# Attention scoring on eight cores: two small layers put into one 64x64 tile shape, with their evictions dealt out by quad

## Chip, cores and metric

The kernel runs on the 8 cores of one Trainium2 chip. Every core runs the same program on its own 512 of 4096 users. The metric is the device time of the slowest core in microseconds, the median over repeated runs.

## What is computed

For each user there are 200 clicked items and one news item, all vectors of 64 numbers. A batch norm over (click, news − click, news) and three dense layers (192 to 128, 128 to 64, 64 to 1) give one attention score per click; the scores weigh the clicks, and a small head makes one number per user of the sum.

```python
emb = jnp.concatenate([user_click, news[:, None, :] - user_click, news_b], axis=-1)
h = _bn(emb, att_bn_gamma, att_bn_beta, att_bn_mean, att_bn_var)
h = jax.nn.relu(jnp.einsum('btf,fh->bth', h, att_W1) + att_b1)      # layer 1
h = jax.nn.relu(jnp.einsum('bth,hk->btk', h, att_W2) + att_b2)      # layer 2
ai = jax.nn.sigmoid(jnp.einsum('btk,ko->bto', h, att_W3) + att_b3)  # layer 3
user = jnp.sum(ai * user_click, axis=1)
# x = [user, news] -> bn -> 128x200 -> leaky relu -> 200x80 -> leaky relu -> 80x1 -> sigmoid
```

All of it is float32.

## The kernel before

**Folding.** The batch norm is folded into the weights of layer 1. What depends on the news item alone is one column `c` per user, so layer 1 is `relu(wu.T @ click + c)` with a contraction over 64.

**Tiling.** Four users are a quad (`NQ` = 128 quads a core), two quads a pair (`NP` = 64 pairs). A quad's clicks lie on 128 partitions: 64 features of two users above (h = 0) and of two other users below (h = 1), each with 2 × 200 = 400 columns (`TOK`). `first(n)` (L438) computes layer 1 of quad n with two matmuls, one for each half h: 64 rows by 128 columns of the array, 400 moving columns, into two PSUM banks. `ps_x` has four banks, so two quads fit. `second(n)` (L447) computes layer 2 with two matmuls of 128 rows by 64 columns, the output of half h in the partitions of h, into one bank; `ps_y` has two banks, one a quad. `third(n)` (L470) computes layer 3 for the pair that starts at quad n, with weights of 32 columns that put each user's scores on a lane of `ps_z`. A float32 matmul shows as two records in the profile.

**Order on TensorE.** One loop over steps m writes the order out by hand: layer 1 of quads 2m and 2m+1, layer 2 of quads 2m−2 and 2m−1, and in every second step layer 3 of two pairs. `sum_up(s)` (L494) weighs the clicks of a small block of 32 users with what GpSimd has spread out (`picked`, L320). In step 3 (`HEAD_READY`) two matmuls (L518) make a bias of the head.

**Evictions.** VectorE empties layer 1 (L620) with `max(x, −c)`, which is the relu less c; what is missing is put right through layer 2 by `g`, made once by L481 and L628. For quads under 36 it takes all 800 columns of each quad; from 36 on ScalarE takes the half h = 1 of every even quad (L348, `ACT_PHASES`) with a true relu, two activations of 200 columns. ScalarE empties all of layer 2 (L360): two activations of 200 columns a quad, bias from `g`. ScalarE also applies the sigmoid of layer 3 (L367), once a block.

**Weighing.** The users come in blocks of 128, 128, 128, 32, 32, 32, 32. For the three large ones VectorE weighs the clicks, one instruction for each of 64 features (L608, `weigh`); `sums_at`, made from `LAG`, `SHARES` and `STEP`, says after which quad's eviction which of them stand. The four small ones go over GpSimd and `sum_up`. Their clicks come in a second layout, by `load_chunk` (800 KB) and one load a small block.

**Loads.** SP issues everything in one queue. `load_unit(u)` brings four quads (800 KB) into a ring of six and waits on `l1_done`; the chunks wait on `sum_done`.

**End.** `user_columns` (L527), two layers and the last matmul (L550), for the blocks 0 to 5 first and the last one behind.

Of the kernel before, what the change touches and what calls it, by code (L numbers as in the profile page):

```python
# [62 lines left out]
def attention_head(nc, clicks_T, clicks_d, clicks_t, news_q, news_n, att_params, din_params, out, dims):  # L63
# [17 lines left out]
    X_RING, H1_RING, H2_RING, CHUNK_RING = 6, 6, 8, 4  # L81
# [17 lines left out]
    LAG, SHARES, STEP = 5, ((0, 680), (100, 900)), 300  # L99
    CHUNK_LEAD = 8  # L100
    sums_at = [[] for _ in range(NQ + 1)]
    steps_left, time_left = [], 0
    for n in range(NQ + 1):
        for s in BY_DVE:
            if n == min(NQ, FIRST[s + 1] + LAG):
                steps_left += [(s, d) for d in range(D)]
        time_left = min(time_left, 0) + [share for start, share in SHARES if n >= start][-1]
        while steps_left and (time_left > 0 or n == NQ):
            time_left -= STEP
            sums_at[n].append(steps_left.pop(0))  # L110

    chunks_after, pe_after = {}, {}
    for k in range(N_CHUNKS):
        needed = [n for n in range(NQ + 1) if (k // CHUNKS, k % CHUNKS * CHUNK_D) in sums_at[n]][0]
        chunks_after.setdefault(min(UNITS - 1, (needed - CHUNK_LEAD) // UNIT + X_RING - 1), []).append(k)
# [8 lines left out]
    ACT_PHASES = ((0, 1, 0), (36, 2, 1))  # L124
    ends = [phase[0] for phase in ACT_PHASES[1:]] + [NQ]
    act_makes = [(n - start) % period < makes for (start, period, makes), end in zip(ACT_PHASES, ends) for n in range(start, end)]

    NEG_C_STEPS = sum(makes > 0 for _, _, makes in ACT_PHASES)

    WARM = 3  # L130
    THIRD_EVERY = 2
# [5 lines left out]
    LAST_THIRD = 3 if THIRD_EVERY == 2 else 2  # L137
    thirds_at = [[] for _ in range(NP + LAST_THIRD)]
    for n in range(0, NQ, 2):
        m = n // 2 + 2  # L140
        thirds_at[m + (m + 1) % THIRD_EVERY].append(n)
    third_ends = [max(m for m in range(NP + LAST_THIRD) if any(block_of[n] == s for n in thirds_at[m])) for s in range(NB)]
    sum_up_at = {s: min(third_ends[s] + 4, NP + LAST_THIRD - 1) for s in BY_PE}
# [3 lines left out]
    with ExitStack() as ctx:  # L147
# [21 lines left out]
        picked = sb("picked", [P, len(BY_PE) * PICKS, PICKED])  # L169
# [6 lines left out]
        g = sb("g", [P, B // 2])  # L176
        pa = sb("pa", [P, ac_all])
# [40 lines left out]
        l1_done = sem("l1_done")  # L218
        h1_dve_done, h1_act_done = sem("h1_dve_done"), sem("h1_act_done")
        l2_done, h2_done = sem("l2_done"), sem("h2_done")  # L220
# [16 lines left out]

        def by_act(n):

            return act_makes[n]  # L240

        def acts(n):

            return sum(act_makes[:n + 1])
# [31 lines left out]
        def _(sp):  # L276
            def load_unit(u):

                if u >= X_RING:
                    sp.wait_ge(l1_done, 2 * UNIT * (u - X_RING + 1))  # L280
                sp.dma_start(xT[:, u % X_RING, :], clicks_T[u]).then_inc(x_loaded[u % X_RING], 16)
# [29 lines left out]
        @block.gpsimd  # L311
        def _(pool):

            pool.wait_ge(din_params_loaded, 16)
            for s in BY_PE:
                pool.wait_ge(att_done, s + 1)
                for i in range(PICKS):
                    k = pick_number(s, i)
                    wait(pool, pick_done, k)
                    nc.gpsimd.tensor_tensor(  # L320
                        picked[:, k, :].rearrange("p (t u) -> p t u", u=USERS_MM),
                        sel[USERS_MM].unsqueeze(1).to_broadcast([P, TOK_MM, USERS_MM]),
                        att_of(s)[:, i * TOK_MM:(i + 1) * TOK_MM].unsqueeze(2).to_broadcast([P, TOK_MM, USERS_MM]),
                        ALU.mult).then_inc(pick_done, 1)

        @block.scalar
        def _(act):
# [14 lines left out]
            def first_out(n):  # L342

                act.wait_ge(l1_done, 2 * n + 2)
                wait(act, l2_done, n - H1_RING + 1)
                for e in range(2):
                    at = TOK + e * T
                    ins = act.activation(h1[:, n % H1_RING, at:at + T], x_bank(n, 1)[:, e * T:(e + 1) * T],  # L348
                                         ACT.Relu, bias=c[:, QUAD * n + 2 + e:QUAD * n + 3 + e])
                ins.then_inc(h1_act_done, 1)  # L350

            def second_out(k):

                if k == 0:
                    act.wait_ge(g_done, 1)
                act.wait_ge(l2_done, k + 1)

                wait(act, l3_done, (k - H2_RING) // 2 + 1)
                for e in range(2):
                    ins = act.activation(h2[:, k % H2_RING, e * T:(e + 1) * T], ps_y[:, k % 2, e * T:(e + 1) * T],  # L360
                                         ACT.Relu, bias=g[:, 2 * k + e:2 * k + e + 1])
                ins.then_inc(h2_done, 1)

            def third_out(s):

                act.wait_ge(l3_done, FIRST[s + 1] // 2)
                act.activation(att_of(s), ps_z[:, s % 2, 0:TP[s]], ACT.Sigmoid, bias=b3c).then_inc(att_done, 1)  # L367

            for m in range(NP + LAST_THIRD):
# [6 lines left out]
                for n in (2 * m, 2 * m + 1):  # L376
                    if n < NQ and by_act(n):
                        first_out(n)
                for k in (2 * m - 2, 2 * m - 1):
                    if 0 <= k < NQ:  # L380
                        second_out(k)
# [25 lines left out]
        def _(pe):  # L407
# [14 lines left out]
            def first(n):  # L422
                if n == 0:
                    pe.wait_ge(wu_ready, 1)

                u = n // UNIT
                if u == 0:
                    pe.wait_ge(x_first[n], 16)
                elif n % UNIT == 0:
                    pe.wait_ge(x_loaded[u % X_RING], 16 * (u // X_RING + (u % X_RING > 0)))  # L430

                wait(pe, h1_dve_done, n - 1)
                if n >= 2 and by_act(n - 2):
                    pe.wait_ge(h1_act_done, acts(n - 2))
                at = (n % UNIT) * TOK
                for h in range(2):
                    lanes = slice(h * D, (h + 1) * D)
                    pe.matmul(x_bank(n, h), wu[lanes, :], xT[lanes, u % X_RING, at:at + TOK], start=True, stop=True  # L438
                              ).then_inc(l1_done, 1)

            def second(n):
                pe.wait_ge(h1_dve_done, n + 1)
                if by_act(n):
                    pe.wait_ge(h1_act_done, acts(n))
                wait(pe, h2_done, n - 1)
                for h in range(2):
                    mm = pe.matmul(ps_y[h * F2:(h + 1) * F2, n % 2, 0:TOK], w2,  # L447
                                   h1[:, n % H1_RING, h * TOK:(h + 1) * TOK], start=True, stop=True)
                mm.then_inc(l2_done, 1)

            def third(n):


                pe.wait_ge(h2_done, n + 2)
                s = block_of[n]
                if n == FIRST[s]:
# [5 lines left out]
                    if s == 1:  # L462
                        pe.wait_ge(din_ready, 2)
                users, parts, tp = BLOCK_USERS[s], PARTS[s], TP[s]
# [11 lines left out]
            first(0)  # L476

            pe.wait_ge(neg_c_done, NEG_C_STEPS)
# [5 lines left out]
            def sum_up(s):  # L484
# [4 lines left out]
                for j in range(PICKS):  # L489
                    k = pick_number(s, j)  # L490
                    pe.wait_ge(pick_done, k + 1)
                    for t in range(j * TOK_MM, (j + 1) * TOK_MM):
                        q, at = t % 4, (t % TOK_MM) * USERS_MM
                        mm = pe.matmul(sums_by_pe(s)[32 * q:32 * q + 32, :], picked[:, k, at:at + USERS_MM],  # L494
# [3 lines left out]
            for m in range(NP + LAST_THIRD):  # L498
                for n in (2 * m, 2 * m + 1):
                    if 0 < n < NQ:  # L500
                        first(n)
                if m == 1:
# [3 lines left out]
                for n in (2 * m - 2, 2 * m - 1):  # L506
                    if 0 <= n < NQ:
                        second(n)
                for n in thirds_at[m]:
                    third(n)  # L510
# [3 lines left out]
                if m == HEAD_READY:  # L514
# [4 lines left out]
                    mm.then_inc(bias_mm, 1)  # L519

# [32 lines left out]
        def _(dve):  # L553
# [38 lines left out]
            for (start, period, makes), end in zip(ACT_PHASES, ends):  # L592
                if makes:
                    dve.memset(neg_c[:, QUAD * start:QUAD * end].rearrange("p (i n h e) -> p i n h e", n=period, h=2, e=2)
                               [:, :, 0:makes, 1, :], 0.0).then_inc(neg_c_done, 1)
            dve.wait_ge(neg_c_done, NEG_C_STEPS)
# [15 lines left out]
            def sums(n):  # L612
                for s, d in sums_at[n]:
                    weigh(s, d)

            for n in range(NQ):
                hs = 1 if by_act(n) else 2
                dve.wait_ge(l1_done, 2 * n + hs)
                wait(dve, l2_done, n - H1_RING + 1)
                dve.tensor_tensor(  # L620
                    h1[:, n % H1_RING, 0:hs * TOK].rearrange("p (h e t) -> p h e t", h=hs, e=2),
                    ps_x[:, 2 * (n % 2):2 * (n % 2) + hs, 0:TOK].rearrange("p h (e t) -> p h e t", e=2),
                    neg_c[:, QUAD * n:QUAD * n + 2 * hs].rearrange("p (h e) -> p h e", e=2).unsqueeze(3)
                    .to_broadcast([P, hs, 2, T]), ALU.max).then_inc(h1_dve_done, 1)
                if n == 0:
# [3 lines left out]
                sums(n)  # L629
# [86 lines left out]
```

## Time and profile before

| | |
|---|---|
| time, median of 3 runs | 261.68 us (261.3 to 263.34) |
| profiled execution, its own time | 264.24 us |
| span of its slowest core (core 6) | 262.6 us |
| spans of all cores | 257.6 to 262.6 us |
| TensorE busy | 248.8 us, 95% |
| VectorE busy | 166.9 us, 64% |
| ScalarE busy | 135.8 us, 52% |
| read from memory | 53.33 MB |

The rows below are of core 6. The profiled run's own time is the one by the clock of the runs; its span goes from the first to the last instruction. In a timeline row the first number is the start in us from the span's start, the second the length of the merged group; PEld is TensorE's load of weights, which runs beside its matmuls.

### The profile page before, as it was taken

How to read it: one execution, taken by the hardware profiler on the slowest of the kernel's cores; microseconds unless marked ns; L12 is line 12 of the kernel's file. 1: busy time of each engine (PE TensorE's matmuls, PEld its weight loads, DVE VectorE, ACT ScalarE, POOL GpSimd, SP SyncE). 2: the span in 40 equal slices, each digit the busy share in tenths (PEclk: the TensorE clock that was granted, in tenths of full speed). 3: DMA queues.
4: the chain of work that ended last, by engine and by line, in shares of the span. 5: the costliest groups of instructions: out<-in, count | busy, mean ns of one | idle time of the engine just before them, and what ended most of it. 6: DMA issues, size and time to landing. Idle time of an engine off the chain costs nothing.

```text
span 262.6 us, 7326 instructions; the slowest of 8 cores (257.6 to 262.6 us)
## 1 busy us (share of the span) xinstructions
PE 248.8 (95%) x2376; PEld 106.7 (41%) x2376; DVE 166.9 (64%) x540; ACT 135.8 (52%) x373; POOL 12.7 (5%) x12
## 2 busy tenths in 40 slices
PE   6799899999999999999999999999999899999774
PEld 2333343443334444343334334343444344464541
DVE  2464655555557777888578777777588996932021
ACT  2115244443376666566666656666666474646222
POOL 0000000000000000000000000000003004040400
PEclk9689999999999999999999999999999999999985
DMA  6998179999989786716698777369828330000000
GB/s 141 300 334 284 80 269 316 291 322 340 345 269 353 201 278 245 280 50 231 234 338 282 256 248 251 127 245 326 284 44 360 125 127 4 2 2 6 2 2 0
DMA packets 9622, 53.80 MB, mean 205 GB/s; under 512 B 1073, under 2 KB 1713, under 8 KB 9074
## 3 DMA queue, kind: packets, MB, share of 16 engines
q1 hardware_dynamic: 9586, 53.34, 60.5%
q8 instruction: 21, 0.34, 0.6%
q14 instruction: 15, 0.12, 0.1%
HBM read 53.33 MB, written 0.00 MB: 203 GB/s over the span
## 4 chain that ended last, share of the span: by engine, by line
PE 90%; DVE 2%; issue 2%; ACT 2%; DMA 1%; ACTq 0%; DVEq 0%
PE ps_x L438 37%; PE ps_y L447 36%; PE ps_z L470 10%; PE ps_z L494 3%; DVE h L620 1%; DMA pa<-att_params 1%; PE ps_x L546 1%; PE ps_y L420 1%; PE ps_y L533 1%; PE ps_y L550 1%; PE ps_x L527 1%; ACT h L360 1%; ACT L330 0%; PE ps_y L481 0%; PE ps_z L415 0%
## 5 line engine op out<-in xcount | busy, mean ns | idle before, releaser
L620 DVE TENSOR_TENSOR h<-ps_x,neg_c 128x800 f32<-128x800 f32 (+1 forms) x128 | 105.9, 838 | 63.6 <-PE ps_x L438 62.0
L360 ACT ACTIVATE h<-ps_y,g 128x200 f32<-128x200 f32 x256 | 90.6, 423 | 75.9 <-PE ps_y L447 75.8
L438 PE MATMUL ps_x<-xT,wu 64*128 64x400 f32 x512 | 106.2, 529 | 3.0 <-DVE h L620 2.9
L447 PE MATMUL ps_y<-h,pa 128*64 128x400 f32 x512 | 100.1, 512 | 0.0
L438 PEld LDWEIGHTS ps_x<-xT,wu 64*128 64x128 f32 x512 | 45.0, 188 | 53.2 <-issue 38.8
L608 DVE SCALAR_TENSOR_TENSOR weighted<-chunk,att 128x200 f32<-128x200 f32 x192 | 63.1, 371 | 0.3 <-issue 0.3
L447 PEld LDWEIGHTS ps_y<-h,pa 128*64 128x64 f32 x512 | 31.1, 136 | 60.4 <-issue 60.3
L348 ACT ACTIVATE h<-ps_x,c 128x200 f32<-128x200 f32 x92 | 34.2, 423 | 23.9 <-PE ps_x L438 23.9
L470 PE MATMUL ps_z<-h,w_slide 128*32 128x50 f32 (+1 forms) x896 | 28.8, 265 | 0.6 <-ACT h L360 0.6
L470 PEld LDWEIGHTS ps_z<-h,w_slide 128*32 128x32 f32 x896 | 16.3, 109 | 22.6 <-issue 20.6
L320 POOL TENSOR_TENSOR picked<-pd,att 128x800 f32<-128x800 f32 x8 | 12.5, 1562 | 234.8 <-ACT att L367 234.2
L608 DVE DVE_READ_ACCUMULATOR weighted<-chunk,att 128x1 f32 x192 | 15.6, 81 | 0.0
L643 DVE SCALAR_TENSOR_TENSOR h<-h 100x480 f32<-100x480 f32 (+1 forms) x4 | 1.7, 425 | 13.1 <-ACT h L392 13.0
L494 PE MATMUL ps_z<-x_pe,picked 128*32 128x64 f32 x400 | 6.8, 220 | 0.6 <-issue 0.5
L494 PEld LDWEIGHTS ps_z<-x_pe,picked 128*32 128x32 f32 x400 | 6.1, 110 | 1.5 <-issue 1.5
L411 PE MATMUL ps_x<-h 128*128 128x512 f32 x6 | 4.4, 887 | 1.9 <-DVE wn L563 1.9
L340 ACT ACTIVATE user<-ps_z 128x64 f32<-128x64 f32 x4 | 0.9, 223 | 5.5 <-PE ps_z L494 5.5
L330 ACT ACT_TABLE_LOAD x1 | 1.3, 1283 | 4.6 <-DVE bn_v L567 4.6
L546 PE MATMUL ps_x<-h,pd 100*80 100x480 f32 (+1 forms) x8 | 3.5, 602 | 0.0
L334 ACT ACTIVATE c<-ps_y,c 128x512 f32<-128x512 f32 x1 | 0.7, 687 | 5.3 <-PE ps_y L420 5.3
L411 PEld LDWEIGHTS ps_x<-h 128*128 128x128 f32 x6 | 1.7, 304 | 3.7 <-issue 3.7
L367 ACT ACTIVATE att<-ps_z,pa 128x50 f32<-128x50 f32 (+1 forms) x7 | 2.5, 356 | 1.1 <-PE ps_z L470 0.8
(53 smaller groups left out, 29.1 us busy)
## 6 DMA issues: line engine op xcount, KB each, us to landing
xT<-clicks_T SPq DMA_DIRECT2D x31, 800.0 KB, 6.3
chunk<-clicks_d SPq DMA_DIRECT2D x24, 800.0 KB, 7.2
x_pe<-clicks_t SPq DMA_DIRECT2D x4, 1600.0 KB, 12.0
xT<-clicks_T SPq DMA_DIRECT2D x4, 200.0 KB, 5.7
pd<-din_params SPq DMA_DIRECT2D x1, 262.5 KB, 9.7
newsT<-news_q SPq DMA_DIRECT2D x1, 256.0 KB, 5.2
pa<-att_params SPq DMA_DIRECT2D x1, 234.0 KB, 3.1
catT<-news_n SPq DMA_DIRECT2D x1, 128.0 KB, 9.8
```

The source lines that it names most:

```text
L320: nc.gpsimd.tensor_tensor(picked[:, k, :].rearrange("p (t u) -> p t u", u=USERS_MM), sel[USERS_MM].unsqueeze(1).to_broadcast([P, TOK_MM, U ...
L348: ins = act.activation(h1[:, n % H1_RING, at:at + T], x_bank(n, 1)[:, e * T:(e + 1) * T], ACT.Relu, bias=c[:, QUAD * n + 2 + e:QUAD * n + ...
L360: ins = act.activation(h2[:, k % H2_RING, e * T:(e + 1) * T], ps_y[:, k % 2, e * T:(e + 1) * T], ACT.Relu, bias=g[:, 2 * k + e:2 * k + e + 1])
L411: pe.matmul(ps_x[:, 3, :], warm[:, 0:P], warm, start=True, stop=True)
L420: pe.matmul(ps_y[:, 0, :], wn[:], newsT[:], start=True, stop=True).then_inc(c_mm, 1)
L438: pe.matmul(x_bank(n, h), wu[lanes, :], xT[lanes, u % X_RING, at:at + TOK], start=True, stop=True).then_inc(l1_done, 1)
L447: mm = pe.matmul(ps_y[h * F2:(h + 1) * F2, n % 2, 0:TOK], w2, h1[:, n % H1_RING, h * TOK:(h + 1) * TOK], start=True, stop=True)
L470: mm = pe.matmul(ps_z[32 * q:32 * q + 32, s % 2, 0:tp], w3_slide[:, 30 - at:62 - at], h2[:, (n + i) % H2_RING, e * T + part * tp:e * T + ( ...
L494: mm = pe.matmul(sums_by_pe(s)[32 * q:32 * q + 32, :], picked[:, k, at:at + USERS_MM], x_pe[:, i, t * D:(t + 1) * D], start=(t < 4), stop= ...
L546: mm = pe.matmul(ps_x[0:ND2, 2 + part, at], wd2[:, h, :], d1v[:, h, at], start=(h == 0), stop=(h == 1))
L608: dve.scalar_tensor_tensor(weighted[:, d % 2, :], chunk[:, k % CHUNK_RING, at:at + T], 1.0, att_of(s), ALU.mult, ALU.mult, accum_out=user[ ...
L620: dve.tensor_tensor(h1[:, n % H1_RING, 0:hs * TOK].rearrange("p (h e t) -> p h e t", h=hs, e=2), ps_x[:, 2 * (n % 2):2 * (n % 2) + hs, 0:T ...
```

## The change

- **One shape.** `first(n, users)` computes layer 1 with tiles of 64 rows by 64 columns: four matmuls abreast (half h, half f of the outputs) where there were two. For the even quad it is called twice, for one of the two users of each half (200 columns) at a time.
- **Layer 2 over halves of K.** `second(j, step)` handles a pair. In step 0 quad i takes rows half f = i of its contraction, in step 1 the other half, accumulating in the same bank. All four 64x64 tiles work in each step. Step 1 waits on `l2_half`, which step 0 sets; the first half of layer 1 of the next even quad stands between them, the other half after. Both banks of `ps_y` are written for one pair, so step 0 waits for both evictions of the pair before. Layer 2 lags layer 1 by two steps (`L2_LAG`).
- **Layer 3** runs every four pairs (`THIRD_EVERY`), the last four pairs one at a time; `H2_RING` grows from 8 to 12.
- **Evictions by quad.** VectorE empties layer 1 of the even quad and layer 2 of the odd one, ScalarE layer 1 of the odd quad (four activations) and layer 2 of the even one (two), layer 2 first in each. VectorE's eviction of layer 2 is `max(y, −g)`; what is missing goes into the bias of the sigmoid, `bias3`. For it come `neg_g`, `g_lanes` (cleared, then 14 small copies on VectorE in step 1) and seven matmuls of one column in step 3.
- **Weighings**: 4, 4 and 5 a step for the three large blocks.
- `picked` becomes a ring of four, so GpSimd waits on `user_mm`. `l1_done` counts quads.

The core of the diff:

```diff
-    X_RING, H1_RING, H2_RING, CHUNK_RING = 6, 6, 8, 4
+    X_RING, H1_RING, H2_RING, CHUNK_RING, PICK_RING = 6, 6, 12, 4, 4
-    LAG, SHARES, STEP = 5, ((0, 680), (100, 900)), 300
+    L2_LAG = 2
+    THIRD_EVERY = 4
+    STEPS_M = NP + L2_LAG + 1
+    thirds_at = [[] for _ in range(STEPS_M)]
+    for j in range(NP):
+        if j < NP - THIRD_EVERY:
+            m = (j // THIRD_EVERY + 1) * THIRD_EVERY + L2_LAG
+        else:
+            m = j + L2_LAG + 1
+        thirds_at[m].append(j)
+    STEPS_A_PAIR = (4, 4, 5)
...
             def first_out(m):      # ScalarE
+                n = 2 * m + 1
+                act.wait_ge(l1_done, n + 1)
+                wait(act, l2_done, 2 * (m - H1_RING // 2) + 2)
+                for h in range(2):
...
+                if 0 <= m - L2_LAG < NP:
+                    second_out(m - L2_LAG)
+                if m < NP:
+                    first_out(m)
...
+            def first(n, users):
...
+                    wait(pe, h1_act_done if n % 2 else h1_dve_done, n // 2)
+                cols = slice(users[0] * T, (users[-1] + 1) * T)
                 for h in range(2):
                     lanes = slice(h * D, (h + 1) * D)
+                    for f in (slice(0, F2), slice(F2, F1)):
+                        mm = pe.matmul(x_bank(n, h)[f, cols], wu[lanes, f],
+                                       xT[lanes, u % X_RING, at + cols.start:at + cols.stop], start=True, stop=True)
+            def second(j, step):
+                if step == 0:
+                    pe.wait_ge(h1_dve_done, j + 1)
+                    pe.wait_ge(h1_act_done, j + 1)
+                    wait(pe, h2_act_done, j)
+                    wait(pe, h2_dve_done, j)
+                else:
+                    pe.wait_ge(l2_half, j + 1)
+                for i in range(2):
+                    f = i if step == 0 else 1 - i
+                    rows = slice(f * F2, (f + 1) * F2)
+                    for h in range(2):
+                        mm = pe.matmul(ps_y[h * F2:(h + 1) * F2, i, 0:TOK], w2[rows, :],
+                                       h1[rows, (2 * j + i) % H1_RING, h * TOK:(h + 1) * TOK],
+                                       start=(step == 0), stop=(step == 1))
+                    if step == 1:
+                        mm.then_inc(l2_done, 1)
+                if step == 0:
+                    mm.then_inc(l2_half, 1)
...
+            for m in range(STEPS_M):
+                j = m - L2_LAG
+                if 0 <= j < NP:
+                    second(j, 0)
+                if 0 < m < NP:
+                    first(2 * m, (0,))
+                if 0 <= j < NP:
+                    second(j, 1)
+                if 0 < m < NP:
+                    first(2 * m, (1,))
+                if m < NP:
+                    first(2 * m + 1, (0, 1))
+                for j in thirds_at[m]:
+                    third(j)
...
+                    pe.wait_ge(g_lanes_done, 3)
+                    for s in range(NB):
+                        mm = pe.matmul(ps_z[:, 1, 2 + s:3 + s], g_lanes[:, s, :], w3, start=True, stop=True)
...
+            def second_out(j):     # VectorE
+                k = 2 * j + 1
+                dve.wait_ge(l2_done, 2 * j + 2)
+                wait(dve, l3_done, j - H2_RING // 2 + 1)
+                dve.tensor_tensor(
+                    h2[:, k % H2_RING, :].rearrange("p (e t) -> p e t", e=2),
+                    ps_y[:, 1, 0:TOK].rearrange("p (e t) -> p e t", e=2),
+                    neg_g[:, 2 * k:2 * k + 2].unsqueeze(2).to_broadcast([P, 2, T]), ALU.max).then_inc(h2_dve_done, 1)
```

## Rows read from the trace of the kernel before

**Rows 1.** The page: busy times of the engines, and the chain by engine

```profile
PE 248.8 (95%) x2376; PEld 106.7 (41%) x2376; DVE 166.9 (64%) x540; ACT 135.8 (52%) x373; POOL 12.7 (5%) x12
...
PE 90%; DVE 2%; issue 2%; ACT 2%; DMA 1%; ACTq 0%; DVEq 0%
```

**Rows 2.** Waits: engine and line, for whom; us in total, times, longest

```profile
PE ps_x L438 <- DVE h L620: 2.9, 4, 1.3
```

**Rows 3.** Timeline, 120 to 128 us: two steps, one with layer 3

```profile
120.24 1.61 PE L438 MATMUL ps_x<-xT,wu 64*128 64x400 f32 x8
...
121.35 0.57 DVE L620 TENSOR_TENSOR h<-ps_x,neg_c 128x400 f32<-128x400 f32 x1 [0.42 <-PE ps_x L438]
121.37 0.74 ACT L348 ACTIVATE h<-ps_x,c 128x200 f32<-128x200 f32 x2 [0.15 <-PE ps_x L438]
...
121.79 1.56 PE L447 MATMUL ps_y<-h,pa 128*64 128x400 f32 x8
121.85 0.36 DVE L608 SCALAR_TENSOR_TENSOR weighted<-chunk,att 128x200 f32<-128x200 f32 x1
...
122.17 0.14 PEld L447 LDWEIGHTS ps_y<-h,pa 128*64 128x64 f32 x2 [0.19 <-issue]
...
122.84 1.42 ACT L360 ACTIVATE h<-ps_y,g 128x200 f32<-128x200 f32 x4 [0.72 <-PE ps_y L447]
...
123.28 0.89 PE L470 MATMUL ps_z<-h,w_slide 128*32 128x200 f32 x16
123.32 0.36 DVE L608 SCALAR_TENSOR_TENSOR weighted<-chunk,att 128x200 f32<-128x200 f32 x1
...
123.60 0.36 DVE L608 SCALAR_TENSOR_TENSOR weighted<-chunk,att 128x200 f32<-128x200 f32 x1
...
124.10 1.61 PE L438 MATMUL ps_x<-xT,wu 64*128 64x400 f32 x8
...
127.14 1.28 PE L438 MATMUL ps_x<-xT,wu 64*128 64x400 f32 x6
```

**Rows 4.** Timeline of TensorE, 123.05 to 123.2 us: layer 2's last pass

```profile
122.84 0.51 PE L447 MATMUL ps_y<-h,pa 128*64 128x400 f32 x2
```

**Rows 5.** Timeline, 200 to 213 us: GpSimd's picks, a late eviction, TensorE behind it

```profile
200.85 3.26 POOL L320 TENSOR_TENSOR picked<-pd,att 128x800 f32<-128x800 f32 x2 [200.15 <-ACT att L367]
...
202.56 1.77 DVE L608 SCALAR_TENSOR_TENSOR weighted<-chunk,att 128x200 f32<-128x200 f32 x1
...
204.55 0.98 DVE L620 TENSOR_TENSOR h<-ps_x,neg_c 128x800 f32<-128x800 f32 x1
...
205.65 0.33 PEld L438 LDWEIGHTS ps_x<-xT,wu 64*128 64x128 f32 x4 [1.92 <-issue]
205.68 0.94 PE L438 MATMUL ps_x<-xT,wu 64*128 64x400 f32 x4 [1.30 <-DVE h L620]
```

**Rows 6.** Groups by line and shape: a clearing of 512 columns (mean 485 ns)

```profile
L562 DVE MEMSET h<- 128x512 f32 x1 | 0.5, 485 | 1.2 <-PEq L651 1.2
```

**Rows 7.** Timeline, 4 to 36 us: two small copies; step 3's end and step 4

```profile
4.66 0.33 DVE L571 COPY w_slide<-pa 64x1 f32<-64x1 f32 x2 [0.17 <-DVE bn_v L567]
...
26.13 0.51 PE L518 MATMUL ps_z<-bn_b,pd 128*100 128x1 f32 x4
...
26.57 0.94 PE L438 MATMUL ps_x<-xT,wu 64*128 64x400 f32 x4
...
29.06 1.56 PE L447 MATMUL ps_y<-h,pa 128*64 128x400 f32 x8
```

**Rows 8.** Timeline, 228 to 263 us: the second visit of L494, step 63, first L527

```profile
232.06 1.65 PE L494 MATMUL ps_z<-x_pe,picked 128*32 128x64 f32 x100
...
236.97 1.61 PE L438 MATMUL ps_x<-xT,wu 64*128 64x400 f32 x8
...
246.12 1.16 PE L527 MATMUL ps_x<-pd,user 128*64 128x128 f32 x12 [0.47 <-ACT user L340]
```

## What the change should do to the time

> **What bounds the kernel now.** I read the chain of waits first: nine tenths of it is TensorE [rows 1]. The page's busy shares say why nothing else could be: VectorE works 64% of the span. The waits agree: TensorE waited for evictions of layer 1 four times, 2.9 us in all [rows 2]. So a layer's matmuls run one after another, and the question is what sets the length of a step (one pair of quads).
>
> The timeline answers it. A step without layer 3 takes 127.14 − 124.10 = 3.04 us, one with layer 3 (two pairs of it) 124.10 − 120.24 = 3.86 us [rows 3]. Inside, a pass over 400 columns takes (122.84 − 122.17)/2 = 0.335 us [rows 3, 4], and there are eight in a step (two passes, two layers, two quads): 2.68 us. The rest lies where the tile shape changes. Layer 2 begins at 121.79, its second pass at 122.17, 0.05 later than a pass lasts: a load of 64 columns that nothing covers. Its last pass starts at 122.84 and layer 3 only at 123.28: 0.10 more than a pass. Layer 1's 1.55 is four passes and 0.21, layer 2's 1.49 four passes and 0.15, layer 3's 0.82 four passes of about 0.17 and 0.14. So a step pays about 0.35 us for changes of shape.
>
> **The change, part by part.** *One shape.* Layers 1 and 2 in 64x64 tiles: the same eight passes, four matmuls abreast where there were two. Four abreast at one pass per pass time is what layer 3 does now (16 records in 0.82 us), in another shape. Splitting layer 1 of the even quad in two adds some 0.02. TensorE alone would need 2.70 us. *Layer 3 every four pairs* is one visit of 8 × 0.17 + 0.03 + 0.11, with 0.10 to leave layer 1 and 0.05 for the first load after: 1.65. With it a step takes 4.35. Four steps: 3 × 2.70 + 4.35 = 12.45 us for TensorE, against 2 × 3.04 + 2 × 3.86 = 13.80 now.
>
> *The evictions.* Work per step stays that of the later stages now: VectorE one of 800 columns and one of 400, ScalarE six of 200. What changes is what waits for them. Layer 2 of a pair now writes both of its banks at once, so its first step waits for both evictions of the pair before, and layer 1 of the even quad waits for VectorE, which empties layer 2 first. I follow this from X, the start of the even quad's first half of layer 1:
>
> - second step of layer 2 starts at X + 0.34, its last pass at X + 0.675; a record ends 0.50 after its pass starts and the evicting engine starts 0.17 later (122.17 + 0.50, ScalarE at 122.84 [rows 3]): evictions start at X + 1.345;
> - VectorE: 400 columns, 0.50 to the next start (121.35 to 121.85), then 800 columns, 0.98 [rows 5]: done at X + 2.83. From that to TensorE's load is 0.12, to its matmul 0.15 (205.53 to 205.65 and 205.68 [rows 5]), and 0.05 of load is bare after a stall: X + 3.03;
> - ScalarE: two of 200, 0.74 [rows 3], done at X + 2.085. Two waits stand in a row before layer 2; a release costs 0.15 up to the matmul, and the wait behind it between nothing and another 0.12. I take 0.10, as a wait is an instruction of its own: layer 2 at X + 2.335, and 0.05 + 0.67 later the next even quad: X + 3.055.
>
> *The wait between layer 2's steps.* First step's last pass starts 0.41 after its start, its record ends at 0.91, load and matmul at 1.06, bare load 1.11, where 0.05 + 0.67 + 0.34 = 1.06 is due: 0.04 late. From below it costs nothing; from above 0.16, were the release another 0.12 slower. I take 0.04 as it follows from the nearest rows. A step without layer 3 then takes 3.10 us; one with it 4.39, since the visit gives the evictions 1.65 us more than they need. So the saved changes of shape turn into waits in three steps of four. VectorE has room: 0.50 + 0.98 + 5 weighings of 0.28 [rows 3] is 2.9. ScalarE needs 2.2.
>
> The Trainium skill (TensorEngine Tiling (Array Packing), Performance Considerations) says that tiling speeds up TensorE and not the emptying of PSUM. Read as a question of throughput, its rule leaves this kernel to TensorE, as 2.9 and 2.2 us of eviction work are hardly over 2.70; that is the first rival below. The trace's latencies give the loop above, and I go by them.
>
> *Start.* VectorE gets a negation, a clearing of 896 columns and 14 small copies. The clearing is 0.85 (0.49 for 512 columns), a copy 0.17 at most (0.33 for two [rows 6, 7]), less where they follow each other; I take 2.9 us together (3.2 at most), behind the third quad's eviction (about 17.4 us). They hold the first eviction of layer 2 by about 0.3 us, as it comes later anyway with the lag of two. TensorE gets seven matmuls of one column, 1.9 us, from 0.44 for two with 100 weight columns (26.13 to 26.57 [rows 7]). Step 4 then starts at about 26.6 us. Now it starts at 26.57, but its layer 2 is at 29.06, 0.95 later than the usual 1.54 after [rows 7]: in effect 27.5.
>
> *Middle.* 59 steps lie from step 4 to step 63. Now: 30 × 3.04 + 29 × 3.86 = 203.1, and 27.5 + 203.1 is 6.4 short of the 236.97 at which step 63 starts [rows 8]. Of that 3.4 are two visits of L494 (1.65 and a change of shape each [rows 8]), 1.3 a wait for VectorE, and 1.7 the smaller matmuls of layer 3 and what I can't place. After: 44 × 3.10 + 15 × 4.39 = 202.3. L494 and the rest stay at 5.1. The wait for VectorE grows: GpSimd's picks (from 200.85 [rows 5]) hold a weighing for 1.77 us instead of 0.36, and layer 1 is 1.30 late [rows 5]. Two such visits meet weighings, with no slack left in the loop: 2.6. Step 63 starts at 26.6 + 202.3 + 5.1 + 2.6 = 236.6.
>
> *End.* From step 63 to the first matmul of L527 is 9.15 us now [rows 8]. After: step 63 with layer 3 of one pair 3.3; first step of layer 2, the wait without cover, second step: 1.7; eviction of this before the last pair may start, 0.33 + 0.74 + 0.37, of which layer 3 covers part: to 6.3; last pair 1.8; layer 3, L494, layer 3 with its shape changes: 2.8; together 10.9, so 1.8 more. The end after it (16.5 us) is unchanged.
>
> *DMA* is as now: SP's loads wait for the same quads, chunks are asked for four steps ahead (12.4 us) as now (13.8), and no load was waited for. The new waits of GpSimd on L494 and of the larger h2 ring are met steps earlier.
>
> Sum: 236.6 + 10.9 + 16.5 = 264.0 against the profiled span of 262.6: +1.4. That run took 264.24 us by the clock that gave the median of 261.68 (the profile adds some 1%), so I put the difference on the median: 261.7 + 1.4 = 263.1 us.
>
> **Rivals.** (1) *TensorE stays the bound*: evictions hide after all, a step takes 2.74. 44 × 0.36 = 15.8 us less: 247.3. For it speaks that neither evicting engine would be full in most steps (VectorE 2.6 of 3.1 us with four weighings, ScalarE 2.2); against it each latency of the loop, which is in the rows. A loop shorter by only 0.15 gives 256.5. 0.24 together.
> (2) *The wait between layer 2's steps costs 0.16 and more.* The time is over 1% slower from 0.06 on; at 0.16 it is 59 × 0.12 = 7.1 us more: 270.2, slower. For it: that wait has a half quad as its only cover, and four loads and matmuls follow it; against it: issue runs at 1.65 us for 100 records [rows 8]. 0.16.
> (3) *The change doesn't do what it says*: 0.10 and 0.05 are lost at each boundary of weights and not of shape. Every boundary in this trace is both. Two lie on the loop (0.30) and four in a step of layer 3 (0.6): 44 × 0.30 + 15 × 0.6 = 22: 285.3. The Trainium skill (TensorEngine Tiling (Array Packing), Key Properties) says that a change of mode drains and one of tile alone doesn't, which no row here shows. 0.06. Four 64x64 tiles that run two abreast would give far over 350 us; 0.03.
>
> **How the numbers follow.** The forecast's own case has 0.51; its range is 258 to 268, from the bounds of the waits (0 to 0.08 between layer 2's steps, 0 to 0.12 for the second wait in a row) and ±1.5 for start and end. 1% (2.6 us) is about what a measurement of this kernel can tell from none. Under 259.1: all of (1) and 0.07 of the forecast: 0.31. Over 264.3: (2), (3) and 0.11 of it: 0.36. Between: 0.33. The range that should hold eight in ten, 254 to 270.5, takes in (2) and the nearer half of (1).
>
> **What would show it.** Right: passes of the two layers 0.335 us apart with no 0.10 between the layers; TensorE waiting some 0.3 us in three steps of four, for ScalarE before layer 2 or VectorE before layer 1; no wait after layer 3; steps of 3.10 and 4.39 us; L527 about 10.9 us after step 63. Wrong: steps near 2.74 (1), a wait before layer 2's second step (2), gaps at each change of weights (3), or a start that comes well off 26.6 us.

## The result, and the profile after

| | before | after |
|---|---|---|
| median | 261.49 us (261.25 to 263.34) | 272.84 us (272.52 to 273.09) |
| ratio of the runs | | 1.040, interval 1.038 to 1.043 |
| spans of the cores | 257.6 to 262.6 us | 264.1 to 271.3 us |
| blocks of code loaded (q8) | 21 | 33 |

The changed kernel is 4.0% slower: 11.4 us, where 1.4 was forecast. The page of core 1, its slowest: engines, code loads, chain, longest groups. It answers to [rows 1].

```profile
PE 247.7 (91%) x3918; PEld 129.0 (48%) x3918; DVE 160.0 (59%) x557; ACT 147.4 (54%) x409; POOL 12.7 (5%) x12
...
q8 instruction: 33, 0.54, 0.8%
...
PE 88%; issue 6%; ACT 2%; DVE 1%; DMA 1%; ACTq 0%; DVEq 0%
...
L458 PE MATMUL ps_y<-h,pa 64*64 64x400 f32 x1024 | 118.2, 515 | 8.1 <-issue 2.2
L439 PE MATMUL ps_x<-xT,wu 64*64 64x200 f32 (+1 forms) x1528 | 120.2, 398 | 1.3 <-issue 0.9
```

Layer 1 has 1528 matmul records where it had 512, layer 2 1024 where it had 512. In the chain, "issue", time in which an engine waited for nothing that the profile shows, went from 2% to 6%: from some 5 to some 16 us.

**The steps came out as forecast.** The timeline of the same stretch, which answers to [rows 3]: layer 2's first step (L458), half of layer 1 (L439), second step, the rest of layer 1.

```profile
127.46 0.90 PE L458 MATMUL ps_y<-h,pa 64*64 64x400 f32 x8
...
128.16 0.57 PE L439 MATMUL ps_x<-xT,wu 64*64 64x200 f32 x8
...
128.54 0.89 PE L458 MATMUL ps_y<-h,pa 64*64 64x400 f32 x8
...
129.24 1.21 PE L439 MATMUL ps_x<-xT,wu 64*64 64x200 f32 x16
...
129.57 0.74 ACT L360 ACTIVATE h<-ps_y,g 128x200 f32<-128x200 f32 x2 [0.66 <-PE ps_y L458]
129.66 0.57 DVE L655 TENSOR_TENSOR h<-ps_y,neg_g 128x400 f32<-128x400 f32 x1 [0.49 <-PE ps_y L458]
130.15 0.98 DVE L644 TENSOR_TENSOR h<-ps_x,neg_c 128x800 f32<-128x800 f32 x1
130.54 0.24 PEld L458 LDWEIGHTS ps_y<-h,pa 64*64 64x64 f32 x8 [0.79 <-issue]
130.57 0.90 PE L458 MATMUL ps_y<-h,pa 64*64 64x400 f32 x8
...
131.24 0.24 PEld L439 LDWEIGHTS ps_x<-xT,wu 64*64 64x64 f32 x8 [0.47 <-issue]
131.27 0.57 PE L439 MATMUL ps_x<-xT,wu 64*64 64x200 f32 x8
```

A step is 130.57 − 127.46 = 3.11 us (forecast 3.10). ScalarE ends at 130.31, layer 2 starts 0.26 later (0.25: a release and a wait behind it). VectorE ends at 131.13, layer 1 starts at 131.27, and from one such start to the next are 3.11 us. The second step of layer 2 starts 0.38 after layer 1's half, 0.04 more than the 0.34 of its passes. A step with layer 3 runs from 119.79 to 124.20: 4.41 (forecast 4.39).

**The loss lies between the steps.** TensorE stops in the middle of a group, for nothing that the semaphores show. Two places of core 1:

```profile
54.11 0.90 PE L458 MATMUL ps_y<-h,pa 64*64 64x400 f32 x7
56.48 0.55 PE L458 MATMUL ps_y<-h,pa 64*64 64x400 f32 x1 [1.48 <-issue]
```

```profile
65.40 0.53 PE L487 MATMUL ps_z<-h,w_slide 128*32 128x200 f32 x4
...
66.97 1.55 PE L487 MATMUL ps_z<-h,w_slide 128*32 128x200 f32 x28 [1.03 <-issue]
```

The first cuts seven records of a group of eight from the eighth. I numbered TensorE's instructions through the trace (a float32 matmul is four: two loads of weights, two matmuls) and noted where the gaps lie and when the last block of code landed, by the 16,384-byte packets of q8:

| gap from (us) | length | instruction | mod 256 | block landed |
|---|---|---|---|---|
| 55.0 | 1.47 | 1212 | 188 | 55.0 |
| 65.9 | 1.03 | 1467 | 187 | 65.4 |
| 134.9 | 0.74 | 3515 | 187 | 134.2 |
| 208.8 | 0.34 | 5819 | 187 | 207.8 |
| 220.8 | 1.06 | 6332 | 188 | 220.4 |
| 226.3 | 1.36 | 6587 | 187 | 226.2 |
| 255.7 | 0.82 | 8123 | 187 | 255.3 |

These are all its idle stretches of 0.3 us and more with no releaser behind the start. All lie at the same place of a block of 256 instructions (16 KB), and TensorE goes on 1.3 to 1.5 us after the block lands. It waits for its own program: that reading is what the experiments test. More is lost than the idle time shown: step 12, with the gap of 1.48 us in it, takes 5.26 us (54.11 to 59.38) where its neighbours take 3.11; with less data traffic (`a_less_dma` below) the same step takes 3.26. The kernel before has 5377 TensorE instructions, the changed one 8500. The Trainium skill (Runtime: NRT & Kernel Launch, Instruction fetch mechanics) says that code comes in 16 KiB blocks of 256 instructions, fetched while the current one runs; both agree with this trace. It also calls the cost of crossing into the next block mostly hidden. In the kernel before it is, up to one stop of 0.51 us near its end on cores 2 and 6; in this one it isn't, and the measurement decides.

By stage, from layer 2's first step in step 4 and in step 63 (slowest cores, us):

| | until step 4 | step 4 to 63 | from step 63 |
|---|---|---|---|
| forecast | 26.6 | 210.0 | 27.4 |
| after, core 1 | 26.5 | 218.2 | 26.6 |

Of the 218.2, 44 × 3.11 + 15 × 4.41 = 203.0 are steps. The gaps of 0.3 us and more at block boundaries are 6.0 in this stage; summed over the whole kernel they are 6.8 us on core 1 and 4.0 to 8.7 on the eight cores.

**The granted clock adds to it on other cores.** On five of the eight cores (not on core 1) TensorE runs 3.4 us at 1.2 GHz instead of 2.4 somewhere between 24.5 and 32.2 us, behind the new matmuls of one column in step 3; in the kernel before no core does so there. On core 3, step 4 takes 28.06 − 23.63 = 4.43 us instead of 3.11:

```profile
23.63 0.90 PE L458 MATMUL ps_y<-h,pa 64*64 64x400 f32 x8
24.35 0.79 PE L439 MATMUL ps_x<-xT,wu 64*64 64x200 f32 x8
24.90 1.57 PE L458 MATMUL ps_y<-h,pa 64*64 64x400 f32 x8
...
28.06 0.85 PE L458 MATMUL ps_y<-h,pa 64*64 64x400 f32 x8
```

A late block can bring the same: on core 0 a gap of 1.71 us at a block boundary ends at 207.2 us, and the granted clock is 0.50 from 208.5 to 211.9; on core 6 a gap of 1.75 us ends at 55.2, and it is 0.50 from 55.4 to 58.8. After the others of this run it stayed at 1.00.

### The profile page after: what moved, and what is told of

It is laid out like the page before. It is cut to its first block, busy times and chain, and to the rows that moved or that the text cites. A ratio compares the mean times of both kernels' runs of the same rounds, so it can differ in the third digit from the quotient of the medians.

```text
span 271.3 us, 10415 instructions; the slowest of 8 cores (264.1 to 271.3 us)
## 1 busy us (share of the span) xinstructions
PE 247.7 (91%) x3918; PEld 129.0 (48%) x3918; DVE 160.0 (59%) x557; ACT 147.4 (54%) x409; POOL 12.7 (5%) x12
## 4 chain that ended last, share of the span: by engine, by line
PE 88%; issue 6%; ACT 2%; DVE 1%; DMA 1%; ACTq 0%; DVEq 0%
PE ps_y L458 39%; PE ps_x L439 33%; PE ps_z L487 9%; PE ps_z L511 2%; DMA pa<-att_params 1%; PE ps_y L420 1%; PE ps_y L559 1%; PE ps_x L572 1%; PE ps_z L544 1%; PE ps_x L553 1%; ACT h L347 1%; ACT L327 0%; PE ps_y L498 0%; PE ps_y L576 0%; PE ps_z L415 0%
## 5 line engine op out<-in xcount | busy, mean ns | idle before, releaser
L458 PE MATMUL ps_y<-h,pa 64*64 64x400 f32 x1024 | 118.2, 515 | 8.1 <-issue 2.2
L439 PE MATMUL ps_x<-xT,wu 64*64 64x200 f32 (+1 forms) x1528 | 120.2, 398 | 1.3 <-issue 0.9
L347 ACT ACTIVATE h<-ps_x,c 128x200 f32<-128x200 f32 x256 | 88.5, 429 | 27.4 <-PE ps_x L439 27.4
L439 PEld LDWEIGHTS ps_x<-xT,wu 64*64 64x64 f32 x1528 | 64.2, 135 | 51.2 <-issue 49.6
L360 ACT ACTIVATE h<-ps_y,g 128x200 f32<-128x200 f32 x128 | 47.8, 424 | 71.1 <-PE ps_y L458 71.1
L655 DVE TENSOR_TENSOR h<-ps_y,neg_g 128x400 f32<-128x400 f32 x64 | 36.8, 574 | 84.1 <-PE ps_y L458 84.1
L644 DVE TENSOR_TENSOR h<-ps_x,neg_c 128x800 f32<-128x800 f32 x64 | 62.8, 981 | 2.3 <-PE ps_x L439 2.0
L631 DVE SCALAR_TENSOR_TENSOR weighted<-chunk,att 128x200 f32<-128x200 f32 x192 | 58.6, 360 | 0.2 <-issue 0.2
L458 PEld LDWEIGHTS ps_y<-h,pa 64*64 64x64 f32 x1024 | 32.2, 131 | 52.7 <-issue 47.8
L317 POOL TENSOR_TENSOR picked<-pd,att 128x800 f32<-128x800 f32 x8 | 12.5, 1560 | 248.2 <-ACT att L369 247.5
L511 PE MATMUL ps_z<-x_pe,picked 128*32 128x64 f32 x400 | 7.0, 220 | 1.9 <-issue 1.9
L511 PEld LDWEIGHTS ps_z<-x_pe,picked 128*32 128x32 f32 x400 | 6.1, 110 | 4.2 <-issue 4.2
L369 ACT ACTIVATE att<-ps_z,bias 128x50 f32<-128x50 f32 (+1 forms) x7 | 2.5, 357 | 3.2 <-PE ps_z L487 3.1
```

Source lines behind the costliest of these rows:

```text
L317: nc.gpsimd.tensor_tensor(picked[:, k % PICK_RING, :].rearrange("p (t u) -> p t u", u=USERS_MM), sel[USERS_MM].unsqueeze(1).to_broadcast([ ...
L439: mm = pe.matmul(x_bank(n, h)[f, cols], wu[lanes, f], xT[lanes, u % X_RING, at + cols.start:at + cols.stop], start=True, stop=True)
L458: mm = pe.matmul(ps_y[h * F2:(h + 1) * F2, i, 0:TOK], w2[rows, :], h1[rows, (2 * j + i) % H1_RING, h * TOK:(h + 1) * TOK], start=(step == ...
L631: dve.scalar_tensor_tensor(weighted[:, d % 2, :], chunk[:, k % CHUNK_RING, at:at + T], 1.0, att_of(s), ALU.mult, ALU.mult, accum_out=user[ ...
L644: dve.tensor_tensor(h1[:, n % H1_RING, :].rearrange("p (h e t) -> p h e t", h=2, e=2), ps_x[:, 0:2, 0:TOK].rearrange("p h (e t) -> p h e t ...
L655: dve.tensor_tensor(h2[:, k % H2_RING, :].rearrange("p (e t) -> p e t", e=2), ps_y[:, 1, 0:TOK].rearrange("p (e t) -> p e t", e=2), neg_g[ ...
```

## The experiments

Theory 1: TensorE's larger program is loaded block by block (queue q8) beside the data of q1, and with much data on its way blocks come late. Theory 2: a step is set by VectorE's loop, and changes of shape cost only where TensorE is the bound. The rivals are with each run. The kernel before took 262.0 to 262.2 us beside these runs. In the diffs L511 is what L494 was.

**Less data, in both kernels** (`a_less_dma`, `b_less_dma`).

```diff
                 if k >= CHUNK_RING:
-                    sp.wait_ge(sum_done, (k - CHUNK_RING + 1) * CHUNK_D)
+                    return
                 sp.dma_start(chunk[:, k % CHUNK_RING, :], ...)
...
-                if u in pe_after:
+                if u in pe_after and pe_after[u] == BY_PE[0]:
```

> The changed kernel with less data traffic: of the 24 loads of clicks for the weighing only the first four are made (the others are left out and the weighings read the old data), and of the four loads for layer L494's successor only one; so the user sums are not the reference's. Theory 1 (code blocks of TensorE arrive late because they queue with data): the idle gaps between 50 and 140 us, which lie at every 256th instruction (1.47, 1.03 and 0.74 us on core 1, 4.8 us together on core 5), are gone, and the slowest core is 3 to 5 us earlier: about 269 us. The gaps from 200 us on (1.06 and 1.36 us on core 1), where 256 instructions last only some 4 us, stay. Rival (the gaps are a fixed price of a block, whatever else moves): the time stays within 1 us of 272.8.

> Control for the run with less data traffic: the same loads left out of the kernel before (20 of 24 loads of clicks for the weighing and three of four for L494), so the user sums are not the reference's. Theory 1 (code blocks of TensorE late behind data): the kernel before has 21 blocks where the changed one has 33 and waits for none of them in the middle, so it stays within 1 us of its 262.2. Rival (less traffic speeds any of these kernels up, for example through data that came late): 3 to 7 us faster, as the changed kernel was.

Measured: the changed kernel took 265.91 us (ratio 1.014, 1.009 to 1.019), 6.9 less than in full; the kernel before 261.79 us, ratio 1.000 (0.998 to 1.002). Of the changed kernel's gaps those at 55, 66 and 135 us are gone on every core; their sum fell from 4.0 to 8.7 us to 0.7 to 1.8 us. More fell than expected: most of those after 200 us too (core 1 is left with 0.61, 0.52 and 0.66 us at 201, 213 and 245 us, none at 221 or 226). The steps are the same 3.11 and 4.41. Both still load their 33 and 21 blocks. So the same traffic costs the one kernel 6.9 us and the other nothing, which a saving of data for its own sake can't do. Nor was it data that came late: after 20 us no engine on any core waits for a load in either kernel, with all loads in place. The 6.9 us are all that the traffic costs the changed kernel; the gaps that can be seen, a median 5.9 us before and 1.5 after, are the larger part, and what each costs beyond its idle time (some 0.5 us in step 12 above) fits the rest.

**Layer 1 alone in smaller matmuls, in the kernel before** (`b_l1_4`, `b_l1_8`, and `b_l1_8_less` with the loads left out too).

```diff
+                for cols in (slice(0, T), slice(T, TOK)):      # b_l1_4: one slice(0, TOK)
                     for h in range(2):
-                    pe.matmul(x_bank(n, h), wu[lanes, :], xT[..., at:at + TOK], ...)
+                        for f in (slice(0, F2), slice(F2, F1)):
+                            mm = pe.matmul(x_bank(n, h)[f, cols], wu[lanes, f], xT[..., at + cols.start:at + cols.stop], ...)
```

> The kernel before with layer 1 alone in 64x64 tiles, four matmuls a quad where there were two; nothing else changed. TensorE's program grows by 1024 instructions, from 5377 to 6401. Theory 1 (the number of TensorE's instructions costs time through the loading of its code): 0 to 3 us slower, with idle gaps at every 256th instruction. Rival (what was lost lies in the evictions, the lag and the end): no change, 261.5 us within 1 us, since all four tiles run abreast and the boundaries between the layers stay.

> The kernel before with layer 1 in 64x64 tiles and one user's 200 columns at a time, eight matmuls a quad where there were two; evictions, layer 2, lag and layer 3 as before. TensorE's program grows by 3072 instructions to about 8450, as in the changed kernel. Theory 1 (code loading): 4 to 9 us slower, 266 to 270 us, with gaps at every 256th instruction. Rival: within 1.5 us of 261.5, since the passes take the same time in sum.

> The kernel before with layer 1 in eight 64x64 matmuls a quad (33 blocks of code), and with the loads left out as in the two runs with less data traffic, so the user sums are not the reference's. Theory 1: the 2.9 us that the eight matmuls cost were code blocks late behind data, so most of it is gone: 261.5 to 263 us. Rival (the eight matmuls cost time by themselves): 264 to 265 us.

| | matmuls a quad | instructions, blocks | us | ratio to before |
|---|---|---|---|---|
| `b_l1_4` | 4 | 6401, 25 | 261.84 | 0.997 (0.994 to 1.001) |
| `b_l1_8` | 8 | 8449, 33 | 264.35 | 1.011 (1.005 to 1.018) |
| `b_l1_8_less` | 8 | 8449, 33 | 260.25 | 0.994 (0.991 to 0.997) |

Smaller matmuls cost nothing in themselves: with the data out of the way eight a quad are even 0.6% under the kernel before. The steps show where that comes from (`b_l1_8_less`, core 6):

```profile
122.19 1.58 PE L440 MATMUL ps_x<-xT,wu 64*64 64x200 f32 x32
...
125.20 1.58 PE L440 MATMUL ps_x<-xT,wu 64*64 64x200 f32 x32
```

A step takes 3.01 us instead of 3.04, one with layer 3 3.83 instead of 3.86: 0.03 us in each of some 60 steps. It would fit the first load of weights after a change of shape, 64 columns long instead of 128; that wasn't tried. `b_l1_4` gains as much in its steps (3.00 us) and loses it again in one late block: every core stops for 1.4 to 1.7 us in L494's successor at 214 to 217 us. So its unchanged time is a sum of two effects. With the data eight a quad cost 2.5 us (264.35 against the run of four), less than the 4 to 9 expected, and the gap looks the same (`b_l1_8`, core 5, inside layer 3 of the small blocks, L474):

```profile
199.04 0.72 PE L474 MATMUL ps_z<-h,w_slide 128*32 128x50 f32 x43
201.24 0.46 PE L474 MATMUL ps_z<-h,w_slide 128*32 128x50 f32 x21 [1.48 <-issue]
```

So 33 blocks cost the kernel before some 2 to 4 us (264.35 against 261.84 and against 260.25) and the changed one some 7. From the traces (all cores, 40 to 240 us), the time from a block's landing to the instruction at which it is needed, and from the boundary before (where the block before it is first needed) to the start of the load:

| | landing to use, median | of these under 1.65 us | boundary to load, median |
|---|---|---|---|
| before | 8.8 us | 7% | 3.0 us |
| after | 1.8 us | 44% | 4.8 us |
| `a_less_dma` | 3.3 us | 17% | 3.2 us |
| `b_l1_8` | 2.7 us | 26% | 3.8 us |
| `b_l1_8_less` | 4.0 us | 12% | 2.1 us |

No block in these was used less than 1.2 us after it landed. Why `b_l1_8` has more margin than the changed kernel with as many blocks wasn't tried. It would fit that its sequencer, which waits for little, runs further ahead of its matmuls than one that stops at a late eviction in each step.

**Layer 3 in every step** (`a_third1`), then also **layer 1 of the even quad whole** (`a_third1_whole`).

```diff
-    THIRD_EVERY = 4
+    THIRD_EVERY = 1
...
+                    first(2 * m, (0, 1))      # a_third1_whole only
-                    first(2 * m, (0,))
...
-                if 0 < m < NP:
-                    first(2 * m, (1,))
```

> The changed kernel with layer 3 in every step, for one pair, instead of every four steps for four. Theory 2 (a step without layer 3 is set by VectorE's loop, 3.11 us where TensorE needs 2.74, so a visit to layer 3 has 0.37 us of free time in it): a step takes 2.74 + 0.34 for the passes + 0.29 for the changes of shape = 3.37 us, four take 13.5 instead of 13.74: 0 to 4 us faster although TensorE changes its shape 45 times more. Rival (TensorE's own work sets the time): 45 visits at 0.29 us, 13 us slower, 286 us.

> The changed kernel with layer 3 in every step and layer 1 of the even quad whole, between the two steps of layer 2: 1024 TensorE instructions fewer (8500 to 7476, 29 blocks of code instead of 33). The loop through VectorE grows by 0.24 to about 3.35 us, still under the 3.40 of a step with layer 3. Theory 1 (what is lost beyond the steps is lost to code blocks): steps stay near 3.40 and the gaps at block boundaries shrink: 1 to 3 us faster than the 270.4 us of the run with layer 3 in every step. Rival (the loop binds): steps of 3.5 and more, 6 us slower.

`a_third1` took 270.42 us (ratio 1.032, 1.029 to 1.035): 2.4 us less than the changed kernel, with three more changes to layer 3's shape in every four steps. Its steps are 3.40 us (expected 3.37), here 124.98 − 121.58:

```profile
121.58 0.90 PE L458 MATMUL ps_y<-h,pa 64*64 64x400 f32 x8
...
124.50 0.55 PE L487 MATMUL ps_z<-h,w_slide 128*32 128x200 f32 x8
124.98 0.90 PE L458 MATMUL ps_y<-h,pa 64*64 64x400 f32 x8
```

Four steps are 13.60 us against 3 × 3.11 + 4.41 = 13.74. So theory 2 holds: fewer visits to layer 3, meant to save changes of shape, saved nothing here. The steps make 15 × 0.14 = 2.1 us of the 2.4; its gaps at boundaries are fewer too, 1.8 to 5.2 us a core. `a_third1_whole` took 267.80 us (1.023, 1.020 to 1.026), 2.6 us less again, with steps of 3.41 to 3.44, that is no shorter, and four blocks fewer, so the gain lies in the gaps. Of these, those of 0.3 us and more at block boundaries between 26 and 240 us are gone on six of the eight cores; core 5 has three (0.54, 1.05, 0.35 us at 196, 203, 216 us), core 6 one (0.50 at 204 us). This is the best of the changed family, and still 2.3% over the kernel before.

**Order of the two waits** (`a_swap`).

```diff
-                    wait(pe, h2_act_done, j)
                     wait(pe, h2_dve_done, j)
+                    wait(pe, h2_act_done, j)
```

> The changed kernel with the two waits before layer 2's first step in the other order, VectorE's eviction first and ScalarE's, which comes last, second. The prediction put 0.10 us on a wait that stands behind the late one. If it is so, layer 2 starts 0.10 earlier after ScalarE's end (0.13 instead of 0.23 us), but the step stays at 3.08 to 3.11, as VectorE's loop is as long: no change in time, within 1 us of 272.8. If VectorE's loop isn't what binds, steps of 3.01 and 4 us faster.

272.17 us (1.042, 1.037 to 1.047): no change. From the timeline:

```profile
131.10 0.74 ACT L360 ACTIVATE h<-ps_y,g 128x200 f32<-128x200 f32 x2 [0.70 <-PE ps_y L458]
...
131.68 0.98 DVE L644 TENSOR_TENSOR h<-ps_x,neg_c 128x800 f32<-128x800 f32 x1
...
132.01 0.57 PE L458 MATMUL ps_y<-h,pa 64*64 64x400 f32 x4
```

Layer 2 starts 0.17 after ScalarE's end at 131.84, where it was 0.26: the wait behind a late one costs 0.09 (taken: 0.10). The step stays 3.10, as layer 1 starts at 132.80, 0.14 after VectorE's end. VectorE's loop binds, which the prediction had as the shorter of the two (see below).

**The large loads spread** (`a_spread`; `a_whole_spread` is `a_third1_whole` with it).

```diff
-        pe_after[8 + i] = s
+        pe_after[6 + 2 * i] = s
```

> The changed kernel, all of its work, with one change: the four loads of 1.6 MB for layer L494's successor are issued behind units 6, 8, 10 and 12 instead of 8, 9, 10 and 11, into a stretch where no data moved. Theory 1: the gaps at block boundaries at about 55 and 65 us (2.5 us together on core 1 and core 5), which lie where these loads keep the data queue full, are gone: 1 to 3 us faster, 270 to 272 us; the later gaps stay. Rival: no change.

> The best of the changed kernel's family: layer 3 in every step, layer 1 of the even quad whole, and the four large loads spread. The run without the spread took 267.8 us and shows small excesses only in steps 11 and 19 to 22; theory 1 gives 0 to 1 us from the spread: 267 us, still 2% over the kernel before, since a step is 3.44 us on average as before, the code is 29 blocks, and start and end are longer.

271.49 us (1.037, 1.033 to 1.042) and 268.07 us (1.023, 1.020 to 1.026). The first is 1.4 us under the changed kernel, but the intervals of the two ratios overlap (1.033 to 1.042 and 1.038 to 1.043), so it shows no difference; the gap at 65 us is gone on every core, the one at 54 is there on seven of eight (1.2 to 2.3 us). When these loads are issued matters little: theory 1's guess at the place of the clash was only half right. The second run shows nothing from it.

**Layer 3 every four pairs, in the kernel before** (`b_third4`; `b_third4_mid` only for the large blocks).

```diff
-    THIRD_EVERY = 2
+    THIRD_EVERY = 4
...
-        thirds_at[m + (m + 1) % THIRD_EVERY].append(n)
+        thirds_at[min(m + (3 - m) % THIRD_EVERY, NP + 1)].append(n)
```

> One part alone in the kernel before: layer 3 every four pairs instead of every two (h2 ring of 12, weighings and sums up moved later to match); shapes, evictions and layer 2 as before. Theory 2 (the kernel before is set by TensorE's own passes and changes of shape, so a saved change of shape is saved time): 15 visits fewer at 0.15 us, 2.2 us faster, 259.5 us. Rival (a visit gives some other engine time it needs): no change.

> The kernel before with layer 3 every four pairs for the three large blocks and every two pairs for the four small ones, as before there. The run with four throughout had its middle 2.6 us shorter and its end 5.7 us longer, as the small blocks' scores came later. Theory 2: the middle stays shorter by 12 visits at 0.15 us and the end is as before: 260.2 us, 1.8 us faster. Rival (what the visits save is given back elsewhere): no change.

`b_third4` took 264.92 us (1.011, 1.009 to 1.014), 1.1% more. Its middle is what theory 2 says: from the first layer 2 to that of step 63, 218.0 us against 220.7 to 221.3 (a median 3.0 for 15 visits, 0.20 each). But the end grew: 26.1 to 27.5 us from that point, where the kernel before has 21.3 to 22.1 on seven cores (24.1 on core 6). The rows say by what. Up to L527 it grew by 2.6 to 3.7 us: a longer visit to layer 3, and on every core a late block in L494, 1.4 to 2.3 us. Behind it the granted clock fell to 1.2 GHz for 3.4 to 6.8 us from 245 us on, again on every core, so what follows grew by another 1.6 to 3.2 us. Core 5, where L533 takes 3.49 us (1.82 on core 5 of the kernel before):

```profile
242.40 1.33 PE L494 MATMUL ps_z<-x_pe,picked 128*32 128x64 f32 x81
245.63 0.53 PE L494 MATMUL ps_z<-x_pe,picked 128*32 128x64 f32 x19 [1.90 <-issue]
...
248.87 3.49 PE L533 MATMUL ps_y<-catT,wd1s 128*100 128x480 f32 x4 [0.81 <-ACT catT L386]
```

`b_third4_mid` took 262.50 us (1.001, 0.997 to 1.004): no change. It keeps the end (21.4 to 22.1 us on all cores), and its middle is 0.7 to 1.3 us shorter on six cores (219.4 to 220.3 us), but 0.1 and 1.9 us longer on cores 3 and 7. The saving goes into L494, into a gap at a block boundary that stops seven of the eight cores for 1.0 to 2.4 us (core 1 has none, and is 1.3 us shorter). On core 7, where the clock then also fell to half for 3.4 us from 216.4:

```profile
212.38 0.76 PE L494 MATMUL ps_z<-x_pe,picked 128*32 128x64 f32 x39
215.55 1.21 PE L494 MATMUL ps_z<-x_pe,picked 128*32 128x64 f32 x61 [2.40 <-issue]
```

## Why the prediction was wrong

It forecast 263.1 us, in 254 to 270.5, and gave slower 0.36. The time was 272.84: outside.

- **The step that failed** is the working of one shape, "the same eight passes, four matmuls abreast where there were two", costed at 0.02 us. Twice as many matmuls (and four times as many for the even quad's layer 1) are also 3123 more instructions, four a matmul, and these have a price of their own: 12 more blocks of code. The sum put this term at nothing without a reason, and no rival had it. The row on issue that I set against a slow issue, 100 records of L494 in 1.65 us [rows 8], shows code that is there. By the runs the missing term is 6.9 us (272.84 − 265.91), and with it the sum is 270.0, inside the range.
- **Steps right in length**: 3.11 and 4.41 us against 3.10 and 4.39; the wait between layer 2's steps 0.04 as taken; the wait behind a late one 0.09 for 0.10; no 0.10 lost between layers in one shape; four tiles abreast (0.34 us a pass); an eviction loop and not TensorE as the bound (`a_swap`, `a_third1`).
- **But by the other loop**: the 3.10 was ScalarE's path (X + 3.055 and the 0.04), with VectorE's at 3.03 and 0.04. In `a_swap` ScalarE's path is 0.09 shorter and the step stays 3.10, so VectorE's is what sets it. Its eviction of layer 2 starts 0.09 after ScalarE's (129.66 and 129.57), where I had both at one moment, and the start of layer 1 behind it took 0.14 for 0.20. That two errors on VectorE's path and the extra wait on ScalarE's give nearly the same number is in part luck.
- **Start**: step 4 at 26.5 us on core 1, 26.6 forecast, but core 1 ran 10.2 us of it at half the clock, where core 6, from which the forecast was made, ran 6.8. Core 0 with 6.8 us has step 4 at 26.1, cores 2 and 7 with none at 23.8 and 23.6. The half-clock stretch in steps 4 and 5 (1.3 us on core 3) was in no term.
- **Middle**: VectorE held by GpSimd's picks was put at 2.6 us and wasn't there: the longest weighing took 0.52 us (1.77 in the kernel before), and the middle of `a_less_dma`, 209.9 us on core 1 and 211.3 on its slowest, is near the 210.0 forecast only because this term stands for smaller excesses that I didn't foresee. What the weighings escaped by wasn't tried.
- **End**: 26.6 us for 27.4, but by two errors: the first matmul of L527's successor came 12.8 us after step 63 starts, not 10.9 (0.8 of it a late block), and the rest took 13.8 where I had left it at 16.5. That 16.5 is core 6 of the kernel before [rows 8], whose granted clock is at half from 254.2 us to its end; the other seven cores take 13.8 to 14.5.
- **In part open**: 265.91 is still 2.8 us over the forecast. In that run 0.7 to 1.8 us of gaps at boundaries remain, L527's successor starts 12.1 to 12.5 us after step 63 on every core (10.9 forecast), and four cores have the half-clock stretch near step 4. What each is worth in the time of the slowest core wasn't separated.
- Rival 2, 270.2 us, lay nearest to the time, by another mechanism: its wait cost 0.04, not 0.16.

## What to carry to other kernels

Count the instructions of a change, not only its passes: splitting matmuls into smaller tiles multiplies them, and where 256 of them last some 8 us instead of 12 (the span over 33 and over 21 blocks), each block of code must get past the data traffic in that time. Compare the parts of a kernel by core, with the granted clock beside them: the slowest core of one run can owe 2.6 us of its end to it. A change of shape that is saved in an engine is only worth its price where no eviction loop takes it back; follow the loop with latencies first, as busy shares (91%, 59%, 54% here) don't show it.

## What the runs showed of the hardware

- TensorE's code came in blocks of 16,384 bytes, 0.9 to 2.1 us each (to 1.8 in the kernel before), and in the five runs of the table none was used before 1.2 us after it landed; in the changed kernel with all its loads the load started a median 4.8 and at most 8.8 us after the boundary before it, with less data a median 3.2.
- Two steps of layer 2 on 64x64 tiles, half the contraction each and added up in PSUM, run in the shape of layer 1 with no time lost between the layers: 0.34 to 0.36 us a pass across the boundaries, 0.335 within one layer, as with two tiles abreast.
- A wait on TensorE behind one that is late adds 0.09 us (0.26 against 0.17 us).
- A stop for code can cost clock as well: gaps of 1.7 us (cores 0 and 6 of the changed kernel), 2.4 us (`b_third4_mid`, core 7) and 1.4 to 2.3 us (`b_third4`, all cores) were followed by 3.4 to 6.8 us at 1.2 GHz. It isn't so after each: core 5 of the changed kernel kept 2.4 GHz after one of 1.57 us.
